# Causal mask of the diagonal score rounds: from a TensorE mask product to an addition inside VectorE's maximum

**Profiler page.** How to read it: one execution, slowest core, us unless ns; L and a number is a source line. 1 busy time by engine, 2 the same in 40 slices (tenths; PEclk the granted TensorE clock), 3 DMA queues, 4 the chain that set the end, 5 groups by cost and what they waited for, 6 DMA issues and landing times.

```text
span 1731.2 us, 30376 instructions
## 1 busy us (share of the span) xinstructions
PE 1633.9 (94%) x11436; PEld 783.6 (45%) x11436; DVE 1095.3 (63%) x1917; ACT 932.0 (54%) x1917; POOL 1078.6 (62%) x585
## 2 busy tenths in 40 slices
PE   6699999777999999999999999999999999999986
PEld 5455555333444544444454444444444444443432
DVE  6644444256877877777787767677766777675022
ACT  4333333214566667566666757575666556564640
POOL 1132233004679487577948757795879487987956
PEclk9899999997999999999999999999999999999998
DMA  7144453517101211310121132115122322211225
GB/s 273 48 132 139 154 172 119 141 55 165 29 29 47 70 42 29 98 35 29 37 74 41 35 99 83 47 32 159 53 65 80 92 77 66 70 41 62 79 81 182
DMA packets 122435, 145.47 MB, mean 84 GB/s; under 512 B 11328, under 2 KB 88640, under 8 KB 122304
## 3 DMA queue, kind: packets, MB, share of 16 engines
q1 hardware_dynamic: 122304, 143.70, 27.4%
HBM read 85.73 MB, written 57.67 MB: 83 GB/s over the span
## 4 chain that ended last, share of the span: by engine, by line
PE 68%; POOL 5%; DVE 1%; DMA 1%; issue 1%; ACT 1%; SPq 0%; POOLq 0%; ACTq 0%
PE o_ps L1039 15%; PE mx_ps L370 14%; PE st_ps L1003 13%; PE ff_ps L1104 8%; PE ff_ps L1088 7%; PE mx_ps L1057 4%; POOL acc L1240 3%; PE mx_ps L1073 3%; PE st_ps L1006 2%; PE mx_ps L372 2%; PE mx_ps L1053 1%; DVE mx L378 1%; DMA qc<-qk_split 1%; DMA gt<-gate 1%; POOL y L1260 1%
## 5 line engine op out<-in xcount | busy, mean ns | idle before, releaser
L378 DVE TENSOR_REDUCE mx<-mx_ps 128x1 f32<-128x512 f32 (+2 forms) x1232 | 716.3, 607 | 220.6 <-PE mx_ps L370 141.5
L1167 ACT ACTIVATE w<-st_ps 128x512 f32<-128x512 f32 (+1 forms) x1152 | 597.1, 571 | 414.7 <-PE st_ps L1003 225.5
L1240 POOL TENSOR_TENSOR acc<-acc,w 128x2048 f32<-128x2048 f32 x136 | 616.3, 4532 | 5.0
L370 PE MATMUL mx_ps<-kb,qc 96*128 96x512 f16 (+2 forms) x1232 | 422.3, 352 | 12.7 <-DMA qc<-qk_split 11.8
L1003 PE MATMUL st_ps<-qc,kb 98*128 98x512 f16 (+3 forms) x1280 | 353.2, 350 | 12.5 <-ACT w L1167 12.5
L1039 PE MATMUL o_ps<-w,vq 128*32 128x512 f32 (+3 forms) x2560 | 294.1, 541 | 0.0
L1246 POOL TENSOR_TENSOR s_tl<-q,s_hd 128x256 f16<-128x256 f32 x160 | 107.6, 674 | 244.9 <-ACT s_hd L1196 244.7
L370 PEld LDWEIGHTS mx_ps<-kb,qc 96*128 96x128 f16 x1232 | 118.2, 97 | 219.3 <-DVE mx L378 117.4
L1088 PE MATMUL ff_ps<-xf,fc_T 128*128 128x256 f16 x1280 | 189.6, 272 | 0.0
L1003 PEld LDWEIGHTS st_ps<-qc,kb 98*128 98x128 f16 x1280 | 115.5, 98 | 159.9 <-ACT w L1167 93.6
L1240 POOL TENSOR_TENSOR acc<-w 128x2048 f32<-128x2048 f32 x24 | 108.8, 4531 | 56.1 <-PE mx_ps L1057 54.7
(11 more groups left out here) (149 smaller groups left out, 1899.8 us busy)
## 6 DMA issues: line engine op xcount, KB each, us to landing
xin<-in_L_attn_X SPq DMA_DIRECT2D x8, 1024.0 KB, 6.6
qk_split<-qk_head SPq DMA_DIRECT2D x64, 128.0 KB
qk_split<-qk_tail SPq DMA_DIRECT2D x64, 128.0 KB
v_split<-v SPq DMA_DIRECT2D x32, 256.0 KB, 5.2
qc<-qk_split SPq DMA_DIRECT2D x32, 256.0 KB, 3.9
kb<-qk_split SPq DMA_DIRECT2D x8, 1024.0 KB, 8.4
vq<-v_split SPq DMA_DIRECT2D x16, 512.0 KB, 7.3
xf<-xf_split SPq DMA_DIRECT2D x16, 512.0 KB, 3.5
```

The lines of the kernel that those rows point to most:

```text
L370: last = nc.tensor.matmul(bank[:, 0:w], q[0:96, h, i * P:(i + 1) * P], k[0:96, h, 0:w], start=True, stop=c != g)
L378: return nc.vector.tensor_reduce(mx[:, k % 2, c, JT * h + i:JT * h + i + 1], bank[:, 0:w], AX.X, ALU.max)
L1167: nc.scalar.activation(w32[:, n % W_RING, h, 0:cols], st_ps[:, (HQ * n + h) % 3, 0:cols], ACT.Exp, scale=SCALE).then_inc(s_exp, 1)
L1240: nc.gpsimd.tensor_tensor(acc[:], first[:], w32[:, n % W_RING], ALU.add).then_inc(s_add, 1)
```

**Starting point.**

- median of 3 runs: 1735.74 us (1734.92 to 1735.82)
- the profiled execution: 1733.02 us
- its span: 1731.2 us
- PE (TensorE matmul) busy: 1633.9 us, 94%
- PEld (TensorE weight load) busy: 783.6 us, 45%
- DVE (VectorE) busy: 1095.3 us, 63%
- ACT (ScalarE) busy: 932.0 us, 54%
- POOL (GpSimd) busy: 1078.6 us, 62%
- chain that ended last, by engine: PE 68%, POOL 5%, DVE 1%, DMA 1%

**Computes.**

```python
def _mhsa(X, ln_g, ln_b, Wq, bq, Wk, bk, Wv, bv, Wo, bo):      # X: (2, 2048, 512), 16 heads of 32
    ...
    scores = jnp.einsum('bhqd,bhkd->bhqk', Q, K) / jnp.sqrt(jnp.float32(D_HEAD))
    causal = jnp.tril(jnp.ones((n_ctx, n_ctx), dtype=bool))
    scores = jnp.where(causal, scores, jnp.float32(-jnp.inf))
    A = jax.nn.softmax(scores, axis=-1)
    AV = jnp.einsum('bhqk,bhkd->bhqd', A, V)
    ...
    return AV @ Wo + bo

h = jnp.einsum('bsd,hd->bsh', xn, ternarize_weight(w_fc))
h = jnp.square(jax.nn.relu(h))
g = _silu(jnp.einsum('bsh,dh->bsd', h, ternarize_weight(w_proj)))
x = x + _mhsa(_layernorm(xn), ...) * g       # in short: attention times the gate, added to x
```

**Patch.** A diagonal round no longer has a second matmul that adds the mask (identity times mask) to its last 128 columns. Instead, VectorE's maximum for such a round becomes one operation that adds a mask to the whole width, writes the sum back to the bank and gives the maximum. The mask tile grows from 128 to 512 columns, zeros ahead of the triangle, and a round of width w uses its last w columns. Rounds off the diagonal are as before, and so are the masks of the scores with keys in the partitions (line 1006).

```diff
-                nc.gpsimd.affine_select(out=kept["mask_qk"][:], in_=kept["mask_qk"][:], compare_op=ALU.is_ge, fill=-BIG,
+                nc.gpsimd.affine_select(out=kept["mask_qk"][:, G - P:G], in_=kept["mask_qk"][:, G - P:G], compare_op=ALU.is_ge, fill=-BIG,
                                         base=0, pattern=[[-1, P]], channel_multiplier=1).then_inc(s_ones, 1)
...
-def round_scores(nc, bank, q, k, kept, r):
+def round_scores(nc, bank, q, k, r):
 
     _, g, h, i, c, w = ROUNDS[r]
-    last = nc.tensor.matmul(bank[:, 0:w], q[0:96, h, i * P:(i + 1) * P], k[0:96, h, 0:w], start=True, stop=c != g)
+    return nc.tensor.matmul(bank[:, 0:w], q[0:96, h, i * P:(i + 1) * P], k[0:96, h, 0:w], start=True, stop=True)
+
+
+def round_maximum(nc, bank, kept, r):
+
+    k, g, h, i, c, w = ROUNDS[r]
+    mx = kept["mx"]
     if c == g:
-        last = nc.tensor.matmul(bank[:, w - P:w], kept["identb"][:], kept["mask_qk"][:], start=False, stop=True)
-    return last
-
-
-def round_maximum(nc, bank, mx, r):
-    k, _, h, i, c, w = ROUNDS[r]
+        return nc.vector.tensor_tensor_reduce(bank[:, 0:w], bank[:, 0:w], kept["mask_qk"][:, G - w:G], 1.0, -BIG, ALU.add, ALU.max,
+                                              mx[:, k % 2, c, JT * h + i:JT * h + i + 1])
     return nc.vector.tensor_reduce(mx[:, k % 2, c, JT * h + i:JT * h + i + 1], bank[:, 0:w], AX.X, ALU.max)
...
-            mask_kq=sb("mask_kq", [P, P], BF16), mask_qk=sb("mask_qk", [P, P], BF16),
+            mask_kq=sb("mask_kq", [P, P], BF16), mask_qk=sb("mask_qk", [P, G], BF16),
```

More of the change, by code:

```diff
@@ L642, in body @@
                                 dve.wait_ge(s_mx, r + 1)
-                                round_maximum(nc, tps[:, r % RING], mx, r).then_inc(s_mr, 1)
+                                round_maximum(nc, tps[:, r % RING], kept, r).then_inc(s_mr, 1)
                 groups(dve, body)
@@ L691, in body @@
                                     pe.wait_ge(s_mr, r + 1 - RING)
-                                round_scores(nc, tps[:, r % RING], q_mx[ROUNDS[r][1]], k_mx[ROUNDS[r][4]], kept, r).then_inc(s_mx, 1)
+                                round_scores(nc, tps[:, r % RING], q_mx[ROUNDS[r][1]], k_mx[ROUNDS[r][4]], r).then_inc(s_mx, 1)
                 groups(pe, body)
@@ L1016, in maxima @@
                         pe.wait_ge(ld_k[u % 2], 32 * (u // 2 + 1))
-                    round_scores(nc, turn(("round", r)), qc[:, k % Q_RING], kb[:, u % 2, :, c * G:(c + 1) * G], kept, r).then_inc(s_turn, 1)
+                    round_scores(nc, turn(("round", r)), qc[:, k % Q_RING], kb[:, u % 2, :, c * G:(c + 1) * G], r).then_inc(s_turn, 1)
                 def transpose_maxima(k):
@@ L1282, in reduce @@
                     dve.wait_ge(s_turn, e + 1)
-                    round_maximum(nc, mx_ps[:, e % 3], mx, r).then_inc(s_taken, 1)
+                    round_maximum(nc, mx_ps[:, e % 3], kept, r).then_inc(s_taken, 1)
                 def join_maxima(k):
```

**Forecast.** The prediction took TensorE to set the pace where the change acts. From 1735.7 us it took off 23.5 for the mask products and added back 2, giving 1714 us, range 1704 to 1731.

**After the run.** Run time went down by 1.1%.

The changed kernel takes 1716.89 us (median of 4 runs, 1716.36 to 1718.34) against 1735.78 us (4 runs): a ratio of 0.9888 with a 95% interval of 0.9876 to 0.99, about 19 us faster. The profiled execution took 1716.36 us, its span is 1714.6 us, 16.6 us less than before.

A forecast was written before the change was run, and what follows sets the result against it.

The forecast's parts named there:

- TensorE bounds the stretch: Where the change acts, TensorE sets the pace: busy 199.87 of 200 us from 800 to 1000 us.
- A mask product is worth its slot, not its row: Third block: each removed product saves 0.06 us, not 0.22; at most 29 us, by chain share 23.5 us.
- The 39 products behind that: Mask products after 400 to 1520 us: bring little, because GpSimd's additions of acc share the chain there.
- VectorE pays, off the path: 480 masked maxima: 60 to 200 ns more each, 30 to 95 us in all, VectorE at most about 80%.
- The reason given: VectorE's extra cost is off the path, since diagonal rounds are the narrow ones, 420 ns for 256 columns.
- The rival: Diagonal rounds take twice as long, VectorE above 90%, three banks stall TensorE: about 1755 us; slower given 0.09.
- The 2 us taken back: Loss of 2 us for moments when a bank comes free later or GpSimd, closer to its limit, holds a step.

**Why the prediction was right, and which term was too small.**

The main cause of the 19 us is the removal of 480 small mask products from TensorE's queue in the attention block, where TensorE set the pace. With the mask left out of the maxima altogether, and so nothing added on VectorE, the kernel took 1717.97 us, a ratio of 0.9889 to the kernel before, as the changed kernel's 0.9888. With the mask product put back beside VectorE's new operation the ratio was 0.9991 (0.9982 to 1.0). So the product is all of the gain, and the new operation costs nothing.

**TensorE bounds the stretch: right.** It was busy for 199.87 of 200 us between 800 and 1000 us. Its granted clock was 1.00 there, that is 2.4 GHz, before and after, so the clock has no part in the difference.

**A mask product is worth its slot, not its row: right.** Its row lasts 0.22 us, which for 480 of them would be 105 us, but the next product started 0.06 us after it. The prediction took 23.5 us for the stretch from 400 to 1520 us from the share of 2.1% in the chain. With GpSimd's additions made lighter in both kernels, which took GpSimd's share of the chain that ended last from 16% to 1% in the changed kernel, the two differed by 26.2 us in all, 26.2 / 480 = 0.055 us a product. From the end of the first query group to the end of the 28th, about 428 to 1523 us, those two differed by 22.6 us, with 430 products between: 0.053 us each, and close to the 23.5 us of the prediction. The 39 products behind that were expected to bring little, and without the relief they brought 0.9 us. The Trainium skill, TensorE: Matmul & The Clock Gate, section Back-to-back issue gap, gives 134 cycles at the full clock for a lone matmul of 128 columns, about 56 ns, which the measured 53 to 55 ns bear out. The same section gives about 81 ns for each matmul of 128 columns in a real stream of weight loads and matmuls, which would make 39 us of 480 products as an estimate; the measurement decides against that here.

**VectorE pays, off the path: right, and the price was set too high.** The prediction allowed 60 to 200 ns more for each masked maximum and up to 80% busy in the middle. The masked maximum of 512 columns took 695 ns against 685 ns, plus a read of the result of 141 ns that overlaps the row before it. Beside the kernel without any mask in the maxima, VectorE was busy for 1113.5 instead of 1088.7 us: 24.8 us for 512 operations, 48 ns each. The middle stands at 151.56 of 200 us, 76%. The reason given, that the masked rounds are the narrow ones, holds only in part: 120 of the 480 are 512 columns wide. What shows that VectorE is off the path is that the time did not fall without the mask in the maxima. The rival, an operation of twice the length that stalls the three banks and brings 1755 us, did not come about.

**The 2 us taken back: the term that was too small.** It stood for banks that come free later and for GpSimd, closer to its limit, holding a step. The first brought nothing: with plain maxima and no mask the time was the same. The second was named in its direction and not in its size. GpSimd held TensorE in the long query groups, those of 15 steps. Six of the eight lost 26 mask products each, 1.4 us, but four of these became only 0.4 us shorter (62.9 to 62.5 us). With GpSimd's additions cut from 4.53 to 3.45 us those four took 61.1 us in the changed kernel and 62.6 us in the kernel before: 1.5 us of gain, all that the products are worth. Over the whole kernel the lighter GpSimd raised the gain from 18.9 to 26.2 us, and from the end of the first group to the end of the 28th from 16.6 to 22.6 us, so GpSimd kept 6 to 7 us of it, not 2.

The traces show how. In the front part of the long groups GpSimd works almost without a pause, and a 0.66 to 0.69 us subtraction that the feed-forward product needs stands in its queue behind an addition of 4.5 us, though its input was ready 10 us before. In the kernel before TensorE came to that product almost as late as the subtraction was done, and lost 0.29 us in each of four groups, 1.2 us in all. With the mask products gone TensorE comes sooner and GpSimd does not: six times the product waited, up to 1.0 us idle, a loss of 6.0 us, and five times the scores waited for ScalarE, 1.1 us, which also went away with the lighter GpSimd. These 7.1 us less the 1.2 us of before are the 6 us.

So the slots were sized well where they were counted, and the share of GpSimd was 4 to 5 us too small. That the time, 1716.9 us, still came within 3 us of the forecast of 1714 us is in part luck: whole times scatter by some us, and between the two profiled executions the gain was 16.6 us where the forecast has 21.5.

**What to carry to other kernels.**

Price a matmul that you take off a saturated TensorE by its slot, the distance to the next start, or by its share of the chain, and never by its row: 55 against 220 ns here. Then ask for every stage which engine comes next. A share of busy time over a long stretch (76% for GpSimd here) hides that its long operations lie close together; look at the queue of that engine for a short operation that TensorE needs and that stands behind a long one. A wait of 0.13 us there, below what a list of waits shows, was the sign in the kernel before; the changed kernel's waits at the same places were up to 1.0 us. And a saving spread evenly over a program can be read back stage by stage from the distances of a repeated marker, which showed at once where it had been lost.

**What the runs showed of the hardware.**

VectorE's operation that adds a second operand, writes the sum back to PSUM and keeps the maximum costs hardly more than the plain maximum over the same columns: 695 against 685 ns for 512 columns, 427 against 420 ns for 256. The separate read of the result, 141 ns in its row, adds only part of that to VectorE's busy time: 48 ns an operation in all.

The new operation, with one operand in PSUM and one in SBUF, did not slow GpSimd: its addition of 2048 columns took 4533 ns in the changed kernel and 4532 before. The Trainium skill, SBUF — State Buffer, section Who interferes with whom, says that a VectorE instruction with at most one SBUF input outside the two-port modes does not contend with GpSimd, and this trace agrees.
